# Running counts of the place stage held in one PSUM bank, and the match results in one bank in place of two

## The chip, the cores and the metric

One core of one Trainium2 chip runs the kernel. The metric is the device time of one execution in microseconds (us); lower is better. The engines go by the profile's names: PE is TensorE (PEld its weight loads), DVE is VectorE, ACT is ScalarE, POOL is GpSimd, SP is SyncE.

## The reference

A graph layer with 3125 nodes and 103125 edges. Each edge has a source node and 32 features. For each node the kernel needs the sum, the maximum and the mean of the features of its edges:

```
seg_sum  = segment_sum(edge_attr, row, N);  seg_max = segment_max(edge_attr, row, N)
cnt      = segment_sum(ones, row, N);       seg_mean = seg_sum / maximum(cnt, 1)
seg_max  = where(cnt > 0, seg_max, 0)
h   = relu(concat([seg_sum, seg_max, seg_mean, u]) @ W1 + b1)
out = layernorm(x + h @ W2 + b2)
```

The edges arrive in an order that has nothing to do with `row` (the input is sorted by the other end of the edge), so the kernel first sorts the edges' rows by node in device memory, then runs segmented scans over the sorted rows, and then fetches one row per node.

## The kernel before, in words

The edges are cut into tiles of 128 and batches of 8 tiles (`BT`): 100 full batches, numbered 0 to 99, and a short batch of 6 tiles at the end. Ten batches make a group (`GB`). The batches form three parts (batches 0 to 19, 20 to 79, 80 to 100), and each part is sorted by itself. A node number (the key) is split into a high number (95 values, `HI`) and a low number (33 values, `LO`).

**Count stage** (L653, L820 to L827). For each batch of a part DVE writes one-hot rows of the keys and PE sums them into a histogram; from that DVE makes the start of each node's range.

**Place stage**, one batch at a time. Each edge's place in the sorted order is a base (what the running counts say for its key) plus its rank among equal keys of its own tile. The steps for batch b:
- DVE writes the one-hots `hot` of the batch (L823, L827); this is done one batch ahead, inside the work of batch b-1.
- PE `turn_batch` (L664, L670): eight small products give the counts per tile (`steps_p`), then eight transposes write `hot_tp`.
- ACT `copy_batch` copies `steps_p` (L513) and then `hot_tp` to SBUF as `hot_t` (L518).
- PE `match_batch` (L681, L682): for each tile two products into a quarter of a PSUM bank, the tile's match matrix. Tiles 0 to 3 (h=0) go to bank `match0`, tiles 4 to 7 (h=1) to bank `match1`. Then the sixteen `entry_p` products (L689, L690), which wait for `parts_ready` from DVE.
- ACT `rank_batch` (L529): for each of the eight tiles one activation and one accumulator read give the rank; after each half it raises `rank_ready`.
- DVE `place_batch`: copies the end of the last running counts into `steps` (L852), scans `steps` into `runs` (L855), splits `runs` into two bf16 parts (cast L859, subtraction L861), writes the next batch's one-hots (L823, L827), multiplies `entry_p` by the one-hots (L865), reduces (L868) and adds base and rank to `place` (L873).
- POOL `scatter_group`: eight indirect DMA issues (L438) write the 8 x 128 edge rows to their places. `place` and `rows` have ten slots; `place` of batch b is written only when POOL has retired batch b-10, and POOL retires a batch two batches late (`LAG`).

`runs` is a pair of SBUF buffers, one per parity of b. Each engine runs its program in order; the order of stages is a list written out by hand (`PLAN`), the same for DVE, PE and ACT. POOL has a list of its own (`POOL_PLAN`) and does almost nothing but scatter until the last batch. Between batches DVE, and with it PE and ACT, turn to other stages: after batch 19 the count of part 1, before batch 26 the stage `heads`, before 30 and 34 scan chunks, before 66 the count of part 2, and so on. "A DVE block" below is such a piece of other work between two batches.

After the last scatter POOL issues the indirect fetches (L469, L478), and a pipeline of PE, ACT and DVE computes the output in eight blocks. It uses the two match banks in turn for the hidden layer (L624, L802).

The order on PE around the match products before the change:

```
for h in range(2):
    if not (isinstance(b, int) and b < 1):
        pe.wait_ge(rank_ready, b * 2 + h - 1)
    for t in range(h * BT // 2, min((h + 1) * BT // 2, nt)):
        o = match[h][:, ...]
```

So the products of half h of batch b wait until ACT has read the same half of batch b-1.

Of the kernel before, what the change touches and what calls it, by code (L numbers as in the profile page):

```python
# [27 lines left out]
ALU = mybir.AluOpType  # L28
ACT = mybir.ActivationFunctionType
AX = mybir.AxisListType  # L30

P = 128
# [3 lines left out]
FN = 64  # L36
FR = 2 * FE
HID = 128
LO = 33
HI = P - LO  # L40
# [72 lines left out]
def gnn_kernel(nc, x, src, edges, u, w1, b1, w2, b2, out):  # L113
# [8 lines left out]
    with ExitStack() as ctx:  # L122
        def sb(name, shape, dt=F32):
            return ctx.enter_context(nc.sbuf_tensor(name, shape, dt))
# [37 lines left out]
        starts = sb("starts", [P, NP_, LO])  # L162
        ones_lo = sb("ones_lo", [P, LO])
        steps = sb("steps", [P, 2, LO, SLOT])
        runs = sb("runs", [P, 2, LO, SLOT])
        part1 = sb("part1", [P, 2, LO, SLOT], BF16)
        part2 = sb("part2", [P, 2, LO, SLOT], BF16)
        picked = sb("picked", [P, BT, LO])
# [68 lines left out]
        rstd = sb("rstd", [NODE_P, NODE_J])  # L237

        hot_tp = bank("hot_tp", BF16)
        match = [bank(f"match{k}") for k in range(2)]  # L240
        steps_p = bank("steps_p")
        entry_p = bank("entry_p")
        misc_p = bank("misc_p")
        cap_p = bank("cap_p")
        const_p = bank("const_p")
        ramp_p = const_p[:, 0:HI]
        keep_p = const_p[:, P:P + LO * SLOT]

# [258 lines left out]
        def _(act):  # L507
# [13 lines left out]
            def rank_batch(b, par, nt=BT):  # L521


                if not (isinstance(b, int) and b < 2):
                    act.wait_ge(place_ready, b - 1)
                for h in range(2):
                    act.wait_ge(match_ready, b * 2 + h + 1)
                    for t in range(h * BT // 2, min((h + 1) * BT // 2, nt)):
                        ins = nc.scalar.activation(rank_of[:, par, t, :], match[h][:, (t % (BT // 2)) * P:(t % (BT // 2) + 1) * P],  # L529
                                                   ACT.Relu, accum_out=rank[:, par, t:t + 1])  # L530
                    ins.then_inc(rank_ready, 1)

# [33 lines left out]
            for step in PLAN:  # L566
                if step[0] == "count":
                    s = step[1]
                    if s == 0:
                        copy_batch(0, 0)  # L570
                    act.wait_ge(table_ready, s + 1)
                    act.dma_start(ends_d[s].rearrange("(p n) -> p n", p=HI), ends[0:HI, :]).then_inc(table_out, 16)
                    act.dma_start(counts_d[s].rearrange("(p n) -> p n", p=HI), hist[0:HI, :]).then_inc(table_out, 16)
                elif step[0] == "load":
                    s = step[1]
                    act.wait_ge(const_ready, 2)
                    act.wait_ge(table_out, 32 * (s + 1))
                    act.dma_start(end_n[0:NODE_P, s, :], by_partition(ends_d[s][0:N_NODES])).then_inc(table_in, 16)
                    act.dma_start(cnt_n[0:NODE_P, s, :], by_partition(counts_d[s][0:N_NODES])).then_inc(table_in, 16)
                elif step[0] == "place":  # L580
                    def pair(b0, short_next=False):
                        for par in range(2):
                            rank_batch(b0 + par, par)
                            copy_batch(b0 + par + 1, 1 - par, RT if short_next and par else BT)
                    first_b, last_b = 2 * step[1], 2 * step[2]
                    if first_b == 0:
                        pair(0)
                        first_b = 2
                    short = last_b == N_BATCH
                    with act.Fori(first_b, last_b - 2 * short, 2) as b:  # L590
                        pair(b)
                    if short:
                        pair(N_BATCH - 2, short_next=True)
                elif step[0] == "rest":
                    rank_batch(N_BATCH, 0, RT)
                    act.wait_ge(bias_p, 2)
                    nc.scalar.activation(bias1[:, :], match[0][:, 200:201], ACT.Identity, bias=b1_s[:, 0:1]).then_inc(h_ready, 1)
                elif step[0] == "scan":
                    s, c = step[1], step[2]
                    k = FIRST_CHUNK[s] + c  # L600
                    a, b = CHUNKS[s][c]
                    act.wait_ge(scanned, k + 1)
                    act.dma_start(scanned_d[s][0:P * M[s], :].rearrange("(p m) f -> p (m f)", p=P)[:, a * FR:b * FR],
                                  rs[:, k % 2, 0:b - a, :].rearrange("p a b -> p (a b)")).then_inc(rs_out[k % 2], 16)
                elif step[0] == "mend":
                    s = step[1]
                    act.wait_ge(mend_done, s + 1)
                    act.dma_start(scanned_d[s][P * M[s] + 1:P * M[s] + 1 + P, :], mended[:, s, :]).then_inc(mend_out, 16)
                elif step[0] == "carry" and step[1] == 0:

                    act.wait_ge(const_ready, 2)
                    act.dma_start(sorted_d[NP_ - 1][P * M[NP_ - 1] - PAD:P * M[NP_ - 1], :],
                                  ramp32[0:PAD, 0:FE]).then_inc(pad_out, 16)
# [3 lines left out]
            for k in range(NB + 3):  # L617
                if 0 <= k - 1 < NB:
                    q = k - 1
                    n = (blocks[q][1] - blocks[q][0]) * NODE_P  # L620
                    act.wait_ge(h_p, q + 1)
                    if q >= 2:
                        act.wait_ge(y_p, q - 1)
                    nc.scalar.activation(ht[:, q % 2, 0:n], match[q % 2][:, 0:n], ACT.Relu,  # L624
                                         bias=bias1[:, 0:1]).then_inc(h_ready, 1)
                if k < NB:
                    a, b = blocks[k]
# [17 lines left out]
        def _(pe):  # L645
# [27 lines left out]
            def match_batch(b, par, nt=BT):  # L673

                pe.wait_ge(hot_t_ready, b + 1)
                for h in range(2):
                    if not (isinstance(b, int) and b < 1):
                        pe.wait_ge(rank_ready, b * 2 + h - 1)
                    for t in range(h * BT // 2, min((h + 1) * BT // 2, nt)):
                        o = match[h][:, (t % (BT // 2)) * P:(t % (BT // 2) + 1) * P]  # L680
                        nc.tensor.matmul(o, hot_t[:, par, t, :], hot_t[:, par, t, :], start=True, stop=False)  # L681
                        ins = nc.tensor.matmul(o, ident_b[:, :], before[:, :], start=False, stop=True)  # L682
                    ins.then_inc(match_ready, 1)
# [10 lines left out]
            for step in PLAN:  # L694
# [42 lines left out]
                elif step[0] == "rest":  # L737
                    match_batch(N_BATCH, 0, RT)
                    pe.wait_ge(w_loaded, 96)
                    pe.wait_ge(rank_ready, N_BATCH * 2 + 2)  # L740
                    nc.tensor.matmul(match[0][:, 200:201], w1_u[:, :], u_s[:, :], start=True, stop=True).then_inc(bias_p, 1)
                    nc.tensor.matmul(match[0][0:NODE_P, 128:128 + FN], one_row[:, 0:NODE_P], b2_s[:, :],
                                     start=True, stop=True).then_inc(bias_p, 1)
                elif step[0] == "heads":
                    s = step[1]
# [38 lines left out]
            for k in range(NB + 2):  # L784
# [11 lines left out]
                if 1 <= k <= NB:  # L796
                    q = k - 1
                    n = (blocks[q][1] - blocks[q][0]) * NODE_P
                    pe.wait_ge(ft_ready, q + 1)
                    if q >= 2:  # L800
                        pe.wait_ge(h_ready, q)
                    nc.tensor.matmul(match[q % 2][:, 0:n], w1_s[:, :], ft[:, q % 2, 0:n],  # L802
                                     start=True, stop=True).then_inc(h_p, 1)
                if k < NB:
                    a, b = blocks[k]
# [11 lines left out]
        def _(dve):  # L817
# [29 lines left out]
            def place_batch(b, par, slot, n0, nt=BT, nxt=BT, ring_used=True):  # L847
# [1 line left out]

                dve.wait_ge(steps_ready, b + 1)  # L850
                dve.wait_ge(dve_step, n0)
                v.tensor_copy(steps[0:HI, par, :, 0], runs[0:HI, 1 - par, :, SLOT - 1]).then_inc(dve_step, 1)  # L852
                dve.wait_ge(dve_step, n0 + 1)
                flat = lambda a: a[0:HI, par, :, :].rearrange("p a b -> p (a b)")
                v.tensor_tensor_scan(flat(runs), keep_p[0:HI, :], flat(steps), 0.0, ALU.mult, ALU.add).then_inc(dve_step, 1)  # L855
                dve.wait_ge(dve_step, n0 + 2)
                if not (isinstance(b, int) and b < 2):
                    dve.wait_ge(entry_ready, b - 1)
                v.tensor_copy(flat(part1), flat(runs)).then_inc(dve_step, 1)  # L859
                dve.wait_ge(dve_step, n0 + 3)  # L860
                v.tensor_tensor(flat(part2), flat(runs), flat(part1), ALU.subtract).then_inc(parts_ready, 1)  # L861
                if nxt:
                    hot_batch(b + 1, 1 - par, nxt)
                dve.wait_ge(entry_ready, b + 1)
# [61 lines left out]
            for step in PLAN:  # L926
# [38 lines left out]
                elif step[0] == "place":  # L965
                    q, q_last = step[1], step[2]
                    if q % HALF == 0 and q // HALF in FIRST_GROUP:

                        st.inc(v.tensor_copy(runs[0:HI, 1, :, SLOT - 1], starts[0:HI, FIRST_GROUP.index(q // HALF), :]))

                    def place_pair(g, k, n0, short_next=False):

# [150 lines left out]
                elif step[0] == "residual":  # L1123
# [3 lines left out]
                    dve.wait_ge(x_loaded, 16)  # L1127

                    st.inc(v.tensor_tensor(x_s[:, :, :], x_s[:, :, :],
                                           match[0][0:NODE_P, 128:128 + FN].unsqueeze(1).to_broadcast([NODE_P, NODE_J, FN]),  # L1130
                                           ALU.add))
                    st.inc(v.tensor_reduce(w2_mean[:, :], w2_s[:, :], AX.X, ALU.add))
                    st.wait(dve)
# [82 lines left out]
```

## Time and profile before

| what | value |
|---|---|
| median of 3 runs | 1180.85 us (1180.33 to 1181.16) |
| the profiled execution's own time | 1178.61 us |
| its span, first to last instruction | 1176.8 us |
| busy: PE, DVE, ACT, POOL | 586.0, 768.6, 390.5, 877.8 us |
| mean granted TensorE clock | 0.559 of full speed |

Busy time is the sum over the instructions of an engine. The chain that ended last is followed back from the last instruction: at each step to what released it, or to the instruction before it on its engine. In the timeline a number in brackets is how long the engine stood idle before the instruction, and what ended that. A wait of POOL's sequencer for a semaphore is shown as POOLq.

### The profile page before, as it was taken

The numbers are of one execution on the slowest core, as the hardware profiler recorded it, in microseconds if no ns is written. First come the engines' busy times: TensorE is split into PE (matmuls) and PEld (weight loads), VectorE is DVE, ScalarE is ACT, GpSimd is POOL, SyncE is SP. The second block draws the span as 40 slices with busy tenths as digits, with TensorE's granted clock in tenths as the row PEclk, the third lists the DMA queues.
The fourth block names the chain that finished last, engine by engine and source line by source line (L and its number), as shares of the span: only waits on it lengthen the run. The fifth ranks groups of instructions, "written<-read, shape, count | busy, mean of one in ns | idle before, by whom it ended". The sixth has DMA issues, their size and how long they took to land.

```text
span 1176.8 us, 20277 instructions
## 1 busy us (share of the span) xinstructions
PE 586.0 (50%) x5866; PEld 504.7 (43%) x5869; DVE 768.6 (65%) x2019; ACT 390.5 (33%) x1891; POOL 877.8 (75%) x913
## 2 busy tenths in 40 slices
PE   6877566665427774444436746544413321600036
PEld 5776455655326764333435716533412221500014
DVE  8778599877897754444339757533349999743913
ACT  6666400243326663333320605433302221400003
POOL 4677777777777777777777777777777777777774
PEclk9987555555565555555555555555555555555559
DMA  2001101030321101011010101101045544003511
GB/s 89 13 13 35 35 13 35 15 124 14 125 72 66 35 13 38 13 35 35 13 35 15 35 13 35 36 13 35 14 169 214 234 165 155 17 12 115 211 28 46
DMA packets 37709, 71.47 MB, mean 61 GB/s; under 512 B 17319, under 2 KB 31552, under 8 KB 35746
## 3 DMA queue, kind: packets, MB, share of 16 engines
q1 hardware_dynamic: 6370, 28.50, 7.2%
q0 software_dynamic: 28288, 15.81, 5.7%
q10 hardware_dynamic: 3008, 26.67, 5.6%
q8 instruction: 16, 0.26, 0.1%
q14 instruction: 27, 0.22, 0.1%
HBM read 30.33 MB, written 40.59 MB: 60 GB/s over the span
## 4 chain that ended last, share of the span: by engine, by line
POOL 66%; issue 24%; DVE 5%; PE 1%; POOLq 1%; DMA 1%; DVEq 1%; ACT 0%
POOL sorted L438 60%; POOL got L478 4%; DVE hot_c L823 3%; POOL feat L478 2%; DVE hot_c L827 1%; PE misc_p L653 1%; DMA sorted<-rows,place 1%; DVEq L940 0%; POOL mended L469 0%; DMA got<-scanned,at_n 0%; DVEq L827 0%; POOLq L450 0%; POOLq L453 0%; POOLq L445 0%; POOLq L444 0%
## 5 line engine op out<-in xcount | busy, mean ns | idle before, releaser
L438 POOL DMA_INDIRECT sorted<-rows,place x806 | 789.1, 979 | 257.1 <-issue 243.9
L529 ACT ACTIVATE rank_of<-match 128x128 bf16<-128x128 f32 x806 | 209.6, 291 | 417.0 <-PE match L682 233.6
L681 PE MATMUL match<-hot_t 128*128 128x128 bf16 x806 | 173.5, 304 | 112.6 <-ACT hot_t L518 112.6
L689 PE MATMUL entry_p<-part,hot_t 95*128 95x33 bf16 x806 | 112.7, 242 | 218.0 <-DVE part L861 218.0
L689 PEld LDWEIGHTS entry_p<-part,hot_t 95*128 95x128 bf16 x806 | 98.4, 126 | 229.2 <-DVE part L861 228.8
L529 ACT ACTIVATION_READ_ACCUMULATOR rank_of<-match 128x1 f32 x806 | 180.0, 223 | 0.0
L682 PE MATMUL match<-before,ident_b 128*128 128x128 bf16 x806 | 176.0, 307 | 0.0
L681 PEld LDWEIGHTS match<-hot_t 128*128 128x128 bf16 x806 | 113.1, 142 | 136.1 <-issue 129.3
L873 DVE TENSOR_TENSOR place<-base,rank 128x8 f32 (+2 forms) x101 | 17.4, 172 | 198.7 <-POOLq L445 157.0
L518 ACT COPY hot_t<-hot_tp 128x1024 bf16<-128x1024 bf16 (+1 forms) x101 | 102.0, 1010 | 46.1 <-PE hot_tp L670 45.8
L682 PEld LDWEIGHTS match<-before,ident_b 128*128 128x128 bf16 x806 | 115.9, 144 | 0.8 <-issue 0.6
L690 PE MATMUL entry_p<-part,hot_t 95*128 95x33 bf16 x806 | 112.9, 242 | 0.0
L653 PE MATMUL misc_p<-hot_c 128*95 128x33 bf16 x798 | 82.5, 248 | 51.1 <-DVE hot_c L827 47.9
L670 PE MATMUL hot_tp<-ident_b,hot 128*128 128x128 bf16 x806 | 103.5, 308 | 0.0
L690 PEld LDWEIGHTS entry_p<-part,hot_t 95*128 95x128 bf16 x806 | 100.3, 128 | 0.0
L653 PEld LDWEIGHTS misc_p<-hot_c 128*95 128x95 bf16 x798 | 71.4, 189 | 62.6 <-DVE hot_c L827 37.6
L513 ACT COPY steps<-steps_p 95x264 f32<-95x264 f32 (+1 forms) x101 | 38.0, 377 | 173.4 <-PE steps_p L664 173.0
L823 DVE TENSOR_TENSOR hot_c<-const_p,hi_b 128x760 bf16<-128x760 f32 x100 | 93.2, 938 | 3.2 <-PE misc_p L653 2.3
L823 DVE TENSOR_TENSOR hot<-const_p,hi_b 128x760 bf16<-128x760 f32 (+1 forms) x101 | 94.8, 939 | 0.0
L670 PEld LDWEIGHTS hot_tp<-ident_b,hot 128*128 128x128 bf16 x806 | 84.9, 149 | 0.0
L664 PE MATMUL steps_p<-hot 128*95 128x33 bf16 x806 | 83.6, 271 | 1.1
L855 DVE TENSOR_TENSOR_SCAN runs<-const_p,steps 95x297 f32<-95x297 f32 x101 | 78.0, 772 | 3.5
(172 smaller groups left out, 865.3 us busy)
## 6 DMA issues: line engine op xcount, KB each, us to landing
scanned<-rs ACTq DMA_DIRECT2D x4, 3840.0 KB
sorted<-rows,place POOLq DMA_INDIRECT x806
rows<-in_edge_attr SPq DMA_DIRECT2D x20, 640.0 KB
xs<-sorted SPq DMA_DIRECT2D x4, 1920.0 KB, 15.2
scanned<-rs ACTq DMA_DIRECT2D x2, 2560.0 KB
scanned<-rs ACTq DMA_DIRECT2D x1, 4288.0 KB
xs<-sorted SPq DMA_DIRECT2D x2, 1280.0 KB, 9.0
xs<-sorted SPq DMA_DIRECT2D x1, 2144.0 KB, 8.3
```

What stands on the lines that cost most here:

```text
L438: pool.indirect_dma_start(out=sorted_d[s], out_offset=bass.IndirectOffsetOnAxis(ap=place[0:n, slot, t:t + 1], axis=0), in_=rows[0:n, slot, ...
L518: nc.scalar.copy(hot_t[:, par, 0:nt, :].rearrange("p a b -> p (a b)"), hot_tp[:, 0:nt * P]).then_inc(hot_t_ready, 1)
L529: ins = nc.scalar.activation(rank_of[:, par, t, :], match[h][:, (t % (BT // 2)) * P:(t % (BT // 2) + 1) * P], ACT.Relu, accum_out=rank[:, ...
L653: ins = nc.tensor.matmul(misc_p[0:HI, 0:LO], one_hot[:, par, t, 0:HI], one_hot[:, par, t, HI:P], start=first and t == 0, stop=final and t ...
L664: ins = nc.tensor.matmul(by_tile[:, :, t], hot[:, par, t, 0:HI], hot[:, par, t, HI:P], start=True, stop=True)
L670: ins = nc.tensor.transpose(hot_tp[:, t * P:(t + 1) * P], hot[:, par, t, :], ident_b[:, :])
L681: nc.tensor.matmul(o, hot_t[:, par, t, :], hot_t[:, par, t, :], start=True, stop=False)
L682: ins = nc.tensor.matmul(o, ident_b[:, :], before[:, :], start=False, stop=True)
L689: nc.tensor.matmul(o, hot_t[0:HI, par, t, :], part1[0:HI, par, :, t], start=True, stop=False)
L690: ins = nc.tensor.matmul(o, hot_t[0:HI, par, t, :], part2[0:HI, par, :, t], start=False, stop=True)
L823: ins = v.tensor_tensor(dst[:, 0:nt, 0:HI], ramp_p.unsqueeze(1).to_broadcast([P, nt, HI]), hi_b[:, bass.ds(c, nt)].unsqueeze(2).to_broadca ...
L855: v.tensor_tensor_scan(flat(runs), keep_p[0:HI, :], flat(steps), 0.0, ALU.mult, ALU.add).then_inc(dve_step, 1)
```

## The change

- `runs` moves from two SBUF buffers (by parity) to a single buffer in a PSUM bank, `runs_p`. The copy L852 reads it, the scan L855 writes it, the cast L859 and the subtraction L861 read it, all on DVE. DVE waits for `parts_ready` of the batch before ahead of the scan.
- The banks are eight in all, so the two match banks become one. Both halves of a batch write the same 512 columns of `match`; PE waits for `rank_ready` to reach `b * 2 + h` in place of `b * 2 + h - 1`, that is, the second half waits until ACT has read the first half of the same batch.
- The hidden layer at the end alternates between `match` and `runs_p`, and the bias products and readers that used `match[0]` use `match`.

```diff
-        runs = sb("runs", [P, 2, LO, SLOT])
...
-        match = [bank(f"match{k}") for k in range(2)]
+        match = bank("match")
+        runs_p = bank("runs_p")
+        h_banks = [match, runs_p]
...
+        runs = runs_p[:, 0:LO * SLOT].rearrange("p (l t) -> p l t", t=SLOT)
...
-                        ins = nc.scalar.activation(rank_of[:, par, t, :], match[h][:, (t % (BT // 2)) * P:(t % (BT // 2) + 1) * P],
+                        ins = nc.scalar.activation(rank_of[:, par, t, :], match[:, (t % (BT // 2)) * P:(t % (BT // 2) + 1) * P],
...
-                    if not (isinstance(b, int) and b < 1):
-                        pe.wait_ge(rank_ready, b * 2 + h - 1)
+                    if not (isinstance(b, int) and b * 2 + h < 1):
+                        pe.wait_ge(rank_ready, b * 2 + h)
...
-                        o = match[h][:, (t % (BT // 2)) * P:(t % (BT // 2) + 1) * P]
+                        o = match[:, (t % (BT // 2)) * P:(t % (BT // 2) + 1) * P]
...
-                v.tensor_copy(steps[0:HI, par, :, 0], runs[0:HI, 1 - par, :, SLOT - 1]).then_inc(dve_step, 1)
+                v.tensor_copy(steps[0:HI, par, :, 0], runs[0:HI, :, SLOT - 1]).then_inc(dve_step, 1)
...
-                v.tensor_tensor_scan(flat(runs), keep_p[0:HI, :], flat(steps), 0.0, ALU.mult, ALU.add).then_inc(dve_step, 1)
+                if not (isinstance(b, int) and b < 1):
+                    dve.wait_ge(parts_ready, b)
+                v.tensor_tensor_scan(runs_flat, keep_p[0:HI, :], flat(steps), 0.0, ALU.mult, ALU.add).then_inc(dve_step, 1)
...
-                v.tensor_copy(flat(part1), flat(runs)).then_inc(dve_step, 1)
+                v.tensor_copy(flat(part1), runs_flat).then_inc(dve_step, 1)
...
-                v.tensor_tensor(flat(part2), flat(runs), flat(part1), ALU.subtract).then_inc(parts_ready, 1)
+                v.tensor_tensor(flat(part2), runs_flat, flat(part1), ALU.subtract).then_inc(parts_ready, 1)
```

## Rows read from the trace of the kernel before

**Rows 1.** The page: clock in 40 slices, the last-ending chain, the costliest group.

```profile
PEclk9987555555565555555555555555555555555559
...
POOL 66%; issue 24%; DVE 5%; PE 1%; POOLq 1%; DMA 1%; DVEq 1%; ACT 0%
...
L438 POOL DMA_INDIRECT sorted<-rows,place x806 | 789.1, 979 | 257.1 <-issue 243.9
```

**Rows 2.** Waits of POOL (engine, line, releaser: us in total, times, longest us).

```profile
POOL sorted L438 <- DVE place L873: 12.6, 4, 11.7
```

**Rows 3.** Timeline, seven instructions: placing (DVE) and first scatter (POOL) of single batches.

```profile
32.45 0.17 DVE L873 TENSOR_TENSOR place<-base,rank 128x8 uint32<-128x8 f32 x1
...
33.54 1.14 POOL L438 DMA_INDIRECT sorted<-rows,place  x1 [11.70 <-DVE place L873]
...
142.66 0.17 DVE L873 TENSOR_TENSOR place<-base,rank 128x8 f32 x1 [5.99 <-POOLq L445]
...
227.53 0.17 DVE L873 TENSOR_TENSOR place<-base,rank 128x8 f32 x1 [0.33 <-DVE base L868]
...
239.78 0.96 POOL L438 DMA_INDIRECT sorted<-rows,place  x1 [0.30 <-issue]
...
359.41 0.17 DVE L873 TENSOR_TENSOR place<-base,rank 128x8 f32 x1 [0.33 <-DVE base L868]
...
383.23 0.97 POOL L438 DMA_INDIRECT sorted<-rows,place  x1 [0.30 <-issue]
```

**Rows 4.** Timeline from 56 to 62.1 us, one batch: match, rank, entry, next match.

```profile
56.29 0.55 DVE L859 CAST part<-runs 95x297 bf16<-95x297 f32 x1
56.53 0.29 PE L681 MATMUL match<-hot_t 128*128 128x128 bf16 x1 [1.18 <-ACT hot_t L518]
...
56.88 0.47 DVE L861 TENSOR_TENSOR part<-runs,part 95x297 bf16<-95x297 f32 x1
...
57.04 1.15 POOL L438 DMA_INDIRECT sorted<-rows,place  x1 [0.30 <-issue]
...
57.60 0.28 ACT L529 ACTIVATE rank_of<-match 128x128 bf16<-128x128 f32 x1 [1.20 <-PE match L682]
...
58.21 0.25 PE L689 MATMUL entry_p<-part,hot_t 95*128 95x33 bf16 x1
...
58.52 0.22 ACT L529 ACTIVATION_READ_ACCUMULATOR rank_of<-match 128x1 f32 x1
...
58.61 0.29 ACT L529 ACTIVATE rank_of<-match 128x128 bf16<-128x128 f32 x1
...
60.94 1.01 ACT L518 COPY hot_t<-hot_tp 128x1024 bf16<-128x1024 bf16 x1 [0.48 <-PE hot_tp L670]
...
62.08 0.29 PE L681 MATMUL match<-hot_t 128*128 128x128 bf16 x1 [1.18 <-ACT hot_t L518]
```

**Rows 5.** Two operations of DVE: L859 (ns min/median/max), L865 (busy us, mean ns).

```profile
L859 DVE CAST part<-runs x101: 310/315/552, 29.4 to 1016.8; 95x297 bf16<-95x297 f32 x101
...
L865 DVE TENSOR_TENSOR picked<-entry_p,hot 128x264 f32<-128x264 f32 x100 | 43.2, 432 | 51.2 <-PE entry_p L690 48.1
```

**Rows 6.** Timeline in three batches that follow a DVE block (batches 20, 26, 34).

```profile
224.51 0.28 ACT L529 ACTIVATE rank_of<-match 128x128 bf16<-128x128 f32 x1 [85.99 <-DMA counts<-hist]
...
277.69 0.22 PE L689 MATMUL entry_p<-part,hot_t 95*128 95x33 bf16 x1 [3.42 <-DVE part L861]
...
356.98 0.22 PE L689 MATMUL entry_p<-part,hot_t 95*128 95x33 bf16 x1 [0.51 <-DVE part L861]
```

**Rows 7.** Line L438, all 806 instructions: duration ns min/median/max.

```profile
L438 POOL DMA_INDIRECT sorted<-rows,place x806: 963/967/1725, 33.5 to 1068.3; - x162
```

**Rows 8.** Waits from 1010 us to the end (us in total, times, longest us).

```profile
DVE mended L1121 <- issue: 26.6, 1, 26.6
```

**Rows 9.** Timeline, placing of batches 12 and 13, at the higher clock for a part.

```profile
98.07 0.17 DVE L873 TENSOR_TENSOR place<-base,rank 128x8 f32 x1 [0.33 <-DVE base L868]
...
102.84 0.17 DVE L873 TENSOR_TENSOR place<-base,rank 128x8 f32 x1 [0.33 <-DVE base L868]
```

More of the change, by code:

```diff
@@ L596, in _ @@
                     act.wait_ge(bias_p, 2)
-                    nc.scalar.activation(bias1[:, :], match[0][:, 200:201], ACT.Identity, bias=b1_s[:, 0:1]).then_inc(h_ready, 1)
+                    nc.scalar.activation(bias1[:, :], match[:, 200:201], ACT.Identity, bias=b1_s[:, 0:1]).then_inc(h_ready, 1)
                 elif step[0] == "scan":
@@ L623, in _ @@
                         act.wait_ge(y_p, q - 1)
-                    nc.scalar.activation(ht[:, q % 2, 0:n], match[q % 2][:, 0:n], ACT.Relu,
+                    nc.scalar.activation(ht[:, q % 2, 0:n], h_banks[q % 2][:, 0:n], ACT.Relu,
                                          bias=bias1[:, 0:1]).then_inc(h_ready, 1)
@@ L740, in _ @@
                     pe.wait_ge(rank_ready, N_BATCH * 2 + 2)
-                    nc.tensor.matmul(match[0][:, 200:201], w1_u[:, :], u_s[:, :], start=True, stop=True).then_inc(bias_p, 1)
-                    nc.tensor.matmul(match[0][0:NODE_P, 128:128 + FN], one_row[:, 0:NODE_P], b2_s[:, :],
+                    nc.tensor.matmul(match[:, 200:201], w1_u[:, :], u_s[:, :], start=True, stop=True).then_inc(bias_p, 1)
+                    nc.tensor.matmul(match[0:NODE_P, 128:128 + FN], one_row[:, 0:NODE_P], b2_s[:, :],
                                      start=True, stop=True).then_inc(bias_p, 1)
@@ L801, in _ @@
                         pe.wait_ge(h_ready, q)
-                    nc.tensor.matmul(match[q % 2][:, 0:n], w1_s[:, :], ft[:, q % 2, 0:n],
+                    nc.tensor.matmul(h_banks[q % 2][:, 0:n], w1_s[:, :], ft[:, q % 2, 0:n],
                                      start=True, stop=True).then_inc(h_p, 1)
@@ L851, in place_batch @@
                 dve.wait_ge(dve_step, n0)
-                v.tensor_copy(steps[0:HI, par, :, 0], runs[0:HI, 1 - par, :, SLOT - 1]).then_inc(dve_step, 1)
+                v.tensor_copy(steps[0:HI, par, :, 0], runs[0:HI, :, SLOT - 1]).then_inc(dve_step, 1)
                 dve.wait_ge(dve_step, n0 + 1)
+                runs_flat = runs_p[0:HI, 0:LO * SLOT]
                 flat = lambda a: a[0:HI, par, :, :].rearrange("p a b -> p (a b)")
-                v.tensor_tensor_scan(flat(runs), keep_p[0:HI, :], flat(steps), 0.0, ALU.mult, ALU.add).then_inc(dve_step, 1)
+                if not (isinstance(b, int) and b < 1):
+                    dve.wait_ge(parts_ready, b)
+                v.tensor_tensor_scan(runs_flat, keep_p[0:HI, :], flat(steps), 0.0, ALU.mult, ALU.add).then_inc(dve_step, 1)
                 dve.wait_ge(dve_step, n0 + 2)
@@ L967, in _ @@
                     if q % HALF == 0 and q // HALF in FIRST_GROUP:
-                        st.inc(v.tensor_copy(runs[0:HI, 1, :, SLOT - 1], starts[0:HI, FIRST_GROUP.index(q // HALF), :]))
+                        st.inc(v.tensor_copy(runs[0:HI, :, SLOT - 1], starts[0:HI, FIRST_GROUP.index(q // HALF), :]))
                     def place_pair(g, k, n0, short_next=False):
@@ L1129, in _ @@
                     st.inc(v.tensor_tensor(x_s[:, :, :], x_s[:, :, :],
-                                           match[0][0:NODE_P, 128:128 + FN].unsqueeze(1).to_broadcast([NODE_P, NODE_J, FN]),
+                                           match[0:NODE_P, 128:128 + FN].unsqueeze(1).to_broadcast([NODE_P, NODE_J, FN]),
                                            ALU.add))
```

## The prediction

> **What bounds the kernel now.** I read the page first. Its chain of what ended last runs through POOL for 66% of the span, with 24% "issue", and through DVE for 5% [rows 1]. The issue time is 243.9 us of small gaps, about 0.3 us in front of each of 806 scatters [rows 1], and POOL's own waits show only one real one, 11.7 us, for the first batch to be placed [rows 2]. So from the first scatter on the time is that of a POOL that never starves: one batch costs it about 10.17 us (8 x (0.967 + 0.305)), whatever the other engines do, as long as places are ready ahead of it.
>
> Third, I laid the placing times (L873) beside the first scatter of each batch. Between two blocks of other DVE work the batches are placed every 5.5 us ("catching up"), until the ring of ten slots is full and DVE is about 87 us ahead. A DVE block then eats that lead. The thinnest places are batch 20, behind the count of part 1 (placed 227.53, scattered from 239.78: 12.3 us ahead, 1.1 us of it the least distance that batch 0 shows: 32.45 to 33.54), and batch 34 (359.41 and 383.23: 23.8 us) [rows 3]. Later blocks find more; batch 96 has 21 us behind a ring full at batch 89, with only seven batches between. The question is thus what the change does to the catching-up period, and what to POOL's instruction.
>
> Fourth, one such period [rows 4]. It is a loop of PE and ACT: match products from 56.53, entry products from 58.21, then the next batch's counts and transposes, ACT's copy of `hot_t` from 60.94 for 1.01 us, next match at 62.08: 5.55 us. DVE is not in it: its subtraction L861 ends at 57.35, 0.86 us ahead of the entry products. Sixteen match products in 1.68 us are 0.105 us each, TensorE's lower level of 1.2 GHz, though the clock row shows 9 in that slice [rows 1]; I go by the starts.
>
> **Part 1: one match bank.** The products of the second half, which now start at 57.35 (eight times 0.107 after 56.53), must wait until ACT has read the first half. ACT begins at 57.60 and its fourth accumulator read ends at 58.52 + 0.22 = 58.74. From ACT's end to PE's next product the copy of `hot_t` shows 0.13 us (60.94 + 1.01 to 62.08). The second half starts at 58.87: 1.52 us later [rows 4]. Behind PE's waiting product stand the entry products, the next counts and the transposes, and behind these ACT's copies and the next match: all of the loop. ACT reads the second half from 59.94 to 61.1 and is free before the next counts are ready at 61.4, so nothing is added there. Period: 5.55 + 1.52 = 7.07 us. Bounds: 1.26 us if the wait ended where ACT starts its fifth activation (58.61), 1.76 us if PE needed 0.37 us to restart in place of 0.13.
>
> Where the ring is full the period is POOL's 10.17 us and the 1.52 us cost nothing; DVE's wait for a slot covers them.
>
> **Part 2: counts in PSUM.** The cast takes 0.31 us at best and 0.55 when POOL is in its way; read from PSUM I give it 0.47: its neighbour with 264 elements out of PSUM takes 0.43 [rows 5], between 0.31 and 0.55. Copy, subtraction and scan: no row shows them with `runs` in PSUM; -0.1 to +0.2 us together. All that lies on DVE ahead of the entry products, which start 2.4 us after L861's end once they are 1.52 us later; the cover is gone only behind a DVE block, where I count 0.2 us. DVE's added wait for the part before it ended long ago: nothing.
>
> POOL's side: L438 has a median of 967 ns but a mean of 979: 9.7 us in all over 806 [rows 1, 7]. The long ones stand by the cast: that of 57.04 takes 1.15 us, right behind a cast stretched to 0.55 [rows 4]. 53 of the scatters that are under or just behind a cast hold 8.3 us of the 9.7; the rest mostly stand beside the compares of `heads`, which stay. With the cast reading PSUM I take all 8.3 away: 2.7 before batch 20, 1.0 from there to batch 34, 4.6 after. Bounds: 0 and 9.7. The Trainium skill (SBUF — State Buffer, Who interferes with whom) has a reason for this: a Vector copy or cast between two SBUF operands may take the port pair shared with GpSimd as an exclusive lock, and an instruction with at most one SBUF input outside those modes does not.
>
> **The sum**, against the profiled execution:
> - Batch 0 is placed 1.5 us later, at 33.95.
> - Batch 19: 19 periods of 7.07 and 0.4 for the two longer first ones: 168.7 (before 142.66, held by the ring). Four periods of before were near 4.7 us, at the higher clock; I take none.
> - Batch 20: plus the 84.87 us from 142.66 to 227.53 [rows 3], plus 1.5. Here ACT comes to the first half only at 224.51 [rows 6], so the whole wait shows. Placed 255.1, scattered from 256.2. POOL would be ready at 239.78 + 1.5 - 2.7 = 238.6: it starves for 17.6 us, and the kernel is 16.4 us late.
> - Batch 34: before, 131.88 us after batch 20. Added: 11 catching-up periods x 1.52 = 16.7; behind blocks 0.2 in batch 26, where the entry products waited 3.42 us for DVE, and 0.9 and 1.0 in batches 30 and 34, where that wait was 0.51 [rows 6]; 1.0 for one period at the higher clock. Placed 255.1 + 151.6 = 406.7, scattered from 407.8; POOL would be ready at 383.23 + 16.4 - 1.0 = 398.6. It starves for 9.2 us more; now 24.6 us late.
> - From there the ring fills again at 3.1 us a batch, and by the same count no later block empties it. The tail: DVE waits 26.6 us for the last mend [rows 8], and loses some 14 of these.
> - Less 4.6: +20.0 us. 1178.6 + 20.0 = 1198.6. The median of the runs stands 2.2 us above the profiled execution; I forecast 1199.
>
> **The rivals.**
> 1. *The lead covers the wait* (ends faster). Were each period longer by 1.0 us or less, batches 20 and 34 would starve POOL for no more than the 8.3 us that it gets back: batch 20 would be scattered from 224.2 + 21d against 237.1 + d, d being the wait per batch, so idle begins at d = 0.64 and the two sides meet near 1.0. At d = 0.5: 1178.6 + 0.5 - 8.3 = 1170.8. For it: POOL shows no wait at all after batch 0. Against it: the lowest bound, 1.26. Chance 0.10, of which 0.03 within 0.2% of before (about what a measurement of this kernel can tell from no change).
> 2. *The long scatters stay*: they come from something other than the cast's operand, and the 8.3 us are not given back: 1198.6 + 8.3 = 1206.9. For it: many casts overlap scatters that stay at 0.97. Chance 0.12.
> 3. *The clock as before*: the catching-up batches still get the higher level in part. Batches 12 to 13 took 4.77 us so [rows 9]. Four or five such periods at about 1 us less: 1194.2. The clock row shows few such slices, and PE will be less busy than where they were, so chance 0.12. The Trainium skill (TensorE: Matmul & The Clock Gate, A second HAM failure mode: psum-queue depth-cycling) states that short idles between groups of matmuls, as PE cycles through PSUM, make the clock swing between its levels; by that rule the sum stays at 1198.6, by the rows left as they were it is 1194.2.
> 4. That the change does not do what it says: the second half might find its data read already. It can't: ACT's first activation starts 0.25 us after the second half's first product [rows 4]. No chance of its own.
>
> **The numbers.** Forecast 0.66; its own range by the bounds of the wait (31 us per us of wait: -8.1 and +7.4) is 1191 to 1206. Rivals 0.10, 0.12, 0.12. The range of 8 in 10 leaves out rival 1 and the outer ends: 1190 to 1208. Faster 0.07, same 0.03, slower 0.90.
>
> **What would show it.** In the new profile: second-half match products 1.26 to 1.76 us later behind the first half, with idle time of PE put down to ACT rank; catching-up placings about 7.07 us apart, batch 19 near 168; two new POOL waits for DVE place, some 17 us at about 239 and 9 us at about 399; the mean of the scatter near 0.969; the cast at about 0.47 and never stretched. I am wrong if the POOL waits are absent (the lead held), if the period grows by less than 1 us (ACT or PE overlap what I put in series), or if the POOL instruction stays at 979 ns.

## The result and the profile after

The changed kernel takes 1197.28 us (median of 4 runs, 1195.43 to 1198.78) against 1180.59 for the kernel before: a ratio of 1.0132, 95% interval 1.0111 to 1.0153. It is slower by some 16.7 us. The forecast was 1199 in a range of 1190 to 1208. The profiled execution took 1198.46 us, with a span of 1196.5.

First the page of the changed kernel, in the order of [rows 1]: the clock row, the chain that ended last by engine, and the scatter (busy us, mean ns, idle before).

```profile
PEclk9999999999999999999999999999999999999997
...
POOL 42%; issue 18%; PE 17%; DVE 11%; ACT 7%; DMA 2%; DVEq 1%; POOLq 1%; ACTq 0%
...
L440 POOL DMA_INDIRECT sorted<-rows,place x806 | 782.9, 971 | 280.4 <-issue 241.1
```

POOL falls from 66% to 42% of the chain, and PE (1% to 17%) and ACT (0% to 7%) are on it now: for part of the span the places come too late. The scatters themselves became shorter, 782.9 us where they had 789.1. The clock row must be read with care, as in [rows 1]: it shows 9 almost throughout, yet the match products below start 0.107 us apart (70.38 to 71.02 in six steps), which is 128 columns at 1.2 GHz. The record's first change of the clock stands at 1161.4 us, 35 us before the end, and up to there the row says 9.

The waits, in the form of [rows 2] (us in total, times, longest us), POOL's and the new one of PE:

```profile
POOL sorted L440 <- DVE place L878: 38.7, 13, 14.9
...
PE match L683 <- ACT rank_of L531: 213.2, 101, 33.1
```

PE waits for ACT's ranks in every one of the 101 batches. POOL's real waits grew from 12.6 to 38.7 us. Where they are is seen in the timeline, batch 19 and then batches 20 and 34 (compare [rows 3]):

```profile
166.47 0.17 DVE L878 TENSOR_TENSOR place<-base,rank 128x8 f32 x1 [0.33 <-DVE base L873]
...
252.38 0.17 DVE L878 TENSOR_TENSOR place<-base,rank 128x8 f32 x1 [0.33 <-DVE base L873]
...
253.44 0.97 POOL L440 DMA_INDIRECT sorted<-rows,place  x1 [14.94 <-DVE place L878]
...
402.30 0.17 DVE L878 TENSOR_TENSOR place<-base,rank 128x8 f32 x1 [0.33 <-DVE base L873]
...
403.26 0.97 POOL L440 DMA_INDIRECT sorted<-rows,place  x1 [7.63 <-DVE place L878]
```

And one catching-up batch of PE and ACT, the counterpart of [rows 4]:

```profile
70.30 0.29 PE L683 MATMUL match<-hot_t 128*128 128x128 bf16 x1 [1.18 <-ACT hot_t L520]
70.38 0.31 PE L684 MATMUL match<-before,ident_b 128*128 128x128 bf16 x1
...
71.02 0.31 PE L684 MATMUL match<-before,ident_b 128*128 128x128 bf16 x1
...
71.37 0.28 ACT L531 ACTIVATE rank_of<-match 128x128 bf16<-128x128 f32 x1 [1.20 <-PE match L684]
...
72.30 0.22 ACT L531 ACTIVATION_READ_ACCUMULATOR rank_of<-match 128x1 f32 x1
...
72.57 0.29 PE L683 MATMUL match<-hot_t 128*128 128x128 bf16 x1 [1.24 <-ACT rank_of L531]
...
73.40 0.25 PE L691 MATMUL entry_p<-part,hot_t 95*128 95x33 bf16 x1
```

In the kernel before, the second half of the batch of [rows 4] began here:

```profile
57.35 0.31 PE L681 MATMUL match<-hot_t 128*128 128x128 bf16 x1
```

The second half starts 2.27 us after the first; before it was 0.82. ACT's fourth read ends at 72.52, and PE's product begins 0.05 us later. Placings are 6.97 us apart (median of the first 19 periods), where they were 5.55.

The cast and the scan with PSUM operands, ns min/median/max:

```profile
L864 DVE CAST part<-runs_p x101: 462/466/468, 29.4 to 1044.9; 95x297 bf16<-95x297 f32 x101
...
L860 DVE TENSOR_TENSOR_SCAN runs_p<-const_p,steps x101: 778/779/780, 28.6 to 1044.1; 95x297 f32<-95x297 f32 x101
```

The cast is slower than its median of before (315 ns, [rows 5]) but is never stretched: 462 to 468 where it had 310 to 552.

### The profile page after: what moved, and what is told of

Its sections match the earlier page's. It is cut to its first block, busy times and chain, and to the rows that moved or that the text cites. A ratio compares the mean times of both kernels' runs of the same rounds, so it can differ in the third digit from the quotient of the medians.

```text
span 1196.5 us, 20437 instructions
## 1 busy us (share of the span) xinstructions
PE 604.8 (51%) x5869; PEld 508.4 (42%) x5869; DVE 777.6 (65%) x2019; ACT 402.6 (34%) x1891; POOL 871.8 (73%) x913
## 4 chain that ended last, share of the span: by engine, by line
POOL 42%; issue 18%; PE 17%; DVE 11%; ACT 7%; DMA 2%; DVEq 1%; POOLq 1%; ACTq 0%
POOL sorted L440 36%; DVE hot_c L825 4%; PE match L683 4%; ACT rank_of L531 4%; POOL got L480 4%; ACT hot_t L520 3%; PE match L684 3%; PE hot_tp L672 3%; PE steps_p L666 2%; POOL feat L480 2%; DMA sorted<-rows,place 2%; PE entry_p L692 2%; PE entry_p L691 2%; DVE rs L1091 1%; DVE rs L1093 1%
## 5 line engine op out<-in xcount | busy, mean ns | idle before, releaser
L440 POOL DMA_INDIRECT sorted<-rows,place x806 | 782.9, 971 | 280.4 <-issue 241.1
L531 ACT ACTIVATE rank_of<-match 128x128 bf16<-128x128 f32 x806 | 212.3, 278 | 519.9 <-PE match L684 347.1
L683 PE MATMUL match<-hot_t 128*128 128x128 bf16 x806 | 186.9, 307 | 324.8 <-ACT rank_of L531 213.2
L683 PEld LDWEIGHTS match<-hot_t 128*128 128x128 bf16 x806 | 108.4, 139 | 376.7 <-ACT rank_of L531 239.8
L684 PE MATMUL match<-before,ident_b 128*128 128x128 bf16 x806 | 192.1, 313 | 0.0
L531 ACT ACTIVATION_READ_ACCUMULATOR rank_of<-match 128x1 f32 x806 | 166.7, 207 | 0.0
L870 DVE TENSOR_TENSOR picked<-entry_p,hot 128x264 f32<-128x264 f32 (+1 forms) x101 | 43.6, 432 | 181.0 <-PE entry_p L692 180.1
L520 ACT COPY hot_t<-hot_tp 128x1024 bf16<-128x1024 bf16 (+1 forms) x101 | 102.0, 1010 | 48.0 <-PE hot_tp L672 47.5
L691 PEld LDWEIGHTS entry_p<-part,hot_t 95*128 95x128 bf16 x806 | 102.5, 129 | 33.0 <-DVE part L866 33.0
L692 PEld LDWEIGHTS entry_p<-part,hot_t 95*128 95x128 bf16 x806 | 102.0, 130 | 0.0
L860 DVE TENSOR_TENSOR_SCAN runs_p<-const_p,steps 95x297 f32<-95x297 f32 x101 | 78.7, 779 | 7.6 <-DVE steps L854 0.7
L666 PEld LDWEIGHTS steps_p<-hot 128*95 128x95 bf16 x806 | 74.4, 193 | 2.4 <-DVE hot L829 2.3
```

The source lines that it names most:

```text
L440: pool.indirect_dma_start(out=sorted_d[s], out_offset=bass.IndirectOffsetOnAxis(ap=place[0:n, slot, t:t + 1], axis=0), in_=rows[0:n, slot, ...
L520: nc.scalar.copy(hot_t[:, par, 0:nt, :].rearrange("p a b -> p (a b)"), hot_tp[:, 0:nt * P]).then_inc(hot_t_ready, 1)
L531: ins = nc.scalar.activation(rank_of[:, par, t, :], match[:, (t % (BT // 2)) * P:(t % (BT // 2) + 1) * P], ACT.Relu, accum_out=rank[:, par ...
L666: ins = nc.tensor.matmul(by_tile[:, :, t], hot[:, par, t, 0:HI], hot[:, par, t, HI:P], start=True, stop=True)
L691: nc.tensor.matmul(o, hot_t[0:HI, par, t, :], part1[0:HI, par, :, t], start=True, stop=False)
L692: ins = nc.tensor.matmul(o, hot_t[0:HI, par, t, :], part2[0:HI, par, :, t], start=False, stop=True)
```

## The experiments

My theory: the wait for the first half lengthens the loop of PE and ACT by 1.42 us a batch; nothing is lost by it until the lead over POOL is used up; and the counts in PSUM, apart from that, give POOL time back. The rivals: DVE's PSUM operands or the single bank as such cost time; each batch's wait costs a share; the long scatters have another cause. Ratios are to the kernel before, run on the same chip.

**One match bank alone.** The changed kernel with `runs` again in two SBUF buffers:

```diff
+        runs = sb("runs", [P, 2, LO, SLOT])
...
-        runs = runs_p[:, 0:LO * SLOT].rearrange("p (l t) -> p l t", t=SLOT)
...
```

> One half of the change alone: one match bank, running counts left in two SBUF buffers. Theory (the wait of the second half adds 1.42 us to a catching-up period, and the counts in PSUM gave POOL some 8 us back): periods of 7.0 us, starved POOL at batches 20 and 34 as in the changed kernel, and long scatters as before: mean scatter 979 ns, time 1203 to 1208 us. Rival (the slower cast and scan in PSUM had a share in the longer period, POOL got nothing back): 1190 to 1197 us, below the changed kernel.

1198.92 us, ratio 1.016 (1.014 to 1.018). Its period is 6.96 us, and POOL stands idle for 13.9 us at batch 20 and 6.3 at batch 34. So this half alone makes all of the loss; the rival by which DVE's PSUM operands share in the longer period falls. My number was too high by 4 us: the mean scatter is 975 ns, not 979. The scatters that are long beside cast or subtraction add up to 4.1 us here, against 8.3 before; with another period the two engines meet at other moments.

**PSUM counts alone, first try.** Two match banks, the counts in PSUM; the bank they need comes from moving the caps of the scans (`cap_p`) to SBUF:

```diff
...
-        cap_p = bank("cap_p")
+        cap_s = sb("cap_s", [P, MMAX])
...
```

> The other half alone: running counts in PSUM, two match banks, room made by moving the caps of the scans from PSUM to SBUF. Theory: period back at 5.6 us, no starved POOL after batch 0, mean scatter near 969 ns, time 1170 to 1174 us. Rival (PSUM operands on DVE lengthen the catching-up period by themselves): period above 6.3 us and a wait of POOL at batch 20. Rival (the long scatters have another cause): mean scatter 979 ns, time 1179 to 1182 us.

1183.72 us, ratio 1.0024 (1.0010 to 1.0039): slower, where I expected 7 to 10 us less. Period and waits are as the theory has them (5.5 us, one wait of 11.9 us at batch 0), but the mean scatter is 981 ns. Not one scatter beside the cast is long now, apart from the first batch's. 57 others are, 9.6 us in all, and all start inside a scan of L1093, which now reads two tensors in SBUF (`cap_s` and `xs`). The timeline of that kernel:

```profile
299.49 0.29 DVE L1093 TENSOR_TENSOR_SCAN rs<-cap_s,xs 128x80 f32<-128x80 f32 x1
299.60 1.03 POOL L440 DMA_INDIRECT sorted<-rows,place  x1 [0.30 <-issue]
```

**PSUM counts alone, second try.** The same with the caps in PSUM too. They are rebuilt in the counts' bank before each of the eight scan chunks, and the 33 last counts are kept in SBUF meanwhile:

```diff
+                    st.inc(v.tensor_copy(kept[0:HI, :], runs[0:HI, :, SLOT - 1]))
+                    st.wait(dve)
+                    st.inc(v.tensor_scalar(runs_p[:, 0:n], misc_p[:, a:b], 2.0, 1.0, ALU.mult, ALU.subtract))
+                    st.wait(dve)
+                    st.inc(v.tensor_scalar(runs_p[:, 0:n], runs_p[:, 0:n], FMAX, None, ALU.mult))
...
+                    st.inc(v.tensor_copy(runs[0:HI, :, SLOT - 1], kept[0:HI, :]))
```

> Two match banks and counts in PSUM again, but with the caps of the scans also in PSUM: they are rebuilt in the counts' bank before each scan chunk, the 33 last counts kept in SBUF meanwhile. Theory (in the version with caps in SBUF it was the scans with two SBUF operands that held POOL, 57 scatters and 9.6 us): those long scatters vanish, mean scatter near 970 ns, period 5.6 us, time 1171 to 1175 us. Rival (counts in PSUM do not pay by themselves): 1179 us or more.

1173.71 us, ratio 0.9937 (0.9912 to 0.9961). The scatters beside the scans are short again:

```profile
L440 POOL DMA_INDIRECT sorted<-rows,place x806 | 782.8, 971 | 257.2 <-issue 243.5
```

So the second half of the change is worth 0.63%, some 7 us, and it did not need the match bank. This version beats both kernels.

**The cast alone.** The kernel before, with the cast written so that it reads only one tensor in SBUF (the keep mask in PSUM, times zero, plus the counts; the same result):

```diff
-                v.tensor_copy(flat(part1), flat(runs)).then_inc(dve_step, 1)
+                v.scalar_tensor_tensor(flat(part1), keep_p[0:HI, :], 0.0, flat(runs), ALU.mult, ALU.add).then_inc(dve_step, 1)
```

> The kernel before with one instruction changed: the cast of the running counts between two SBUF buffers becomes a multiply by zero and add with the keep mask in PSUM as its first operand, same result. Theory (the cast's form lengthens POOL's scatters): scatter mean falls from 979 to about 970 ns, time 1171 to 1174 us though the instruction takes 0.46 us in place of 0.31 to 0.55. Rival (the subtraction with two SBUF operands is what holds POOL): scatter mean stays at 979 ns, time within 1 us of before.

1176.21 us, ratio 0.9973 (0.9961 to 0.9986): between the two.

```profile
L438 POOL DMA_INDIRECT sorted<-rows,place x806 | 785.4, 974 | 257.2 <-issue 244.5
```

25 scatters are still long, 4.0 us in all, and each starts inside the subtraction L861, which reads counts and first part, two tensors in SBUF. One of them:

```profile
62.92 0.47 DVE L861 TENSOR_TENSOR part<-runs,part 95x297 bf16<-95x297 f32 x1
63.06 1.16 POOL L438 DMA_INDIRECT sorted<-rows,place  x1 [0.30 <-issue]
```

So without the cast's old form 4.3 of the 8.3 us are gone, and with the counts in PSUM all but 0.2. I had put all of it down to the cast. The trace of the kernel before says more: of its 53 long scatters 18 start inside a cast (1.5 us) and 35 inside a subtraction (6.8 us), that of 57.04 in [rows 4] among these. All 53 end 0.82 to 0.85 us after the end of the cast or subtraction in which they start: the scatter loses what is left of that instruction. The cast has a share in the subtraction's part too: 27 of the 35 follow a cast that was stretched (0.37 us and more), and then the next scatter always starts 0.15 or 0.16 us into the subtraction. How much each of the two costs by itself is not shown; the subtraction was not changed alone.

**Hiding the wait.** The changed kernel, with PE's entry products moved between its two match halves:

```diff
                     ins.then_inc(match_ready, 1)
-                pe.wait_ge(parts_ready, b + 1)
...
+                    if h == 0:
+                        entry_batch(b, par, nt)
```

> The changed kernel with PE's entry products of a batch moved between its two match halves, so that they run while ACT reads the first half. Theory (the wait counts because it stands in series in a loop of PE and ACT): 1.0 us of the 1.42 is hidden, period 5.9 to 6.2 us, POOL starves by less than 2 us in all, time 1170 to 1176 us. Rival (a single bank costs by itself, as by collisions of PE writes and ACT reads): period stays near 7 us, time 1190 us or more.

1174.11 us, ratio 0.9953 (0.9938 to 0.9968). From its timeline:

```profile
83.56 0.29 PE L693 MATMUL match<-hot_t 128*128 128x128 bf16 x1 [1.18 <-ACT hot_t L520]
...
84.49 0.22 PE L681 MATMUL entry_p<-part,hot_t 95*128 95x33 bf16 x1
...
85.83 0.29 PE L693 MATMUL match<-hot_t 128*128 128x128 bf16 x1 [0.16 <-ACT rank_of L531]
```

The halves are still 2.27 us apart, but the entry products fill the gap: PE waits 0.16 us, the period is 5.96, batch 20 is placed 4.3 us before its first scatter (1.1 of it the least distance), and POOL has no wait above 0.3 us after batch 0. The second half still starts as soon as ACT has read the first, and nothing else is lost; the rival, a cost of the single bank as such, falls. One reordering turns the change from 1.3% slower to 0.5% faster.

**The same with the counts in SBUF**, by the edit of the first experiment:

> One match bank with PE's entry products between the halves, but the running counts back in SBUF: what PSUM counts are worth where POOL is not starved. Theory: mean scatter back up from 971 to 977 to 979 ns and time 5 to 8 us above the 1174.1 of the version with the counts in PSUM, 1179 to 1182 us. Rival (the gain of that version came from elsewhere): within 2 us of 1174.1.

1181.11 us, ratio 0.9992 (0.9979 to 1.0005), mean scatter 979 ns. Against the version with PSUM counts the scatters take 6.6 us more (788.8 for 782.2 us busy) and the ratio is 0.39% higher, 4.6 us: the share of the PSUM counts, with no match bank in play. And with a single match bank, so ordered, the kernel takes the time of the kernel before.

**The size of the wait.** The kernel before, with idle copies on ACT ahead of the copy of `hot_t`; no bank and no buffer is moved. Four sizes, of which the smallest and the largest ran first:

```diff
+                nc.scalar.copy(pad_s[:, 0:384], hot_tp[:, 0:384])
                 nc.scalar.copy(hot_t[:, par, 0:nt, :].rearrange("p a b -> p (a b)"),
```

> The kernel before with an idle copy of 384 columns on ACT ahead of the copy of hot_t in each batch: some 0.45 us more in the loop of PE and ACT, nothing else touched. Theory (a period's growth costs nothing until the lead of the ring at batch 20 is used up, from 0.9 us on when the scatters stay long): period 6.0 us, no waits of POOL after batch 0, time within 2 us of the kernel before (1179 to 1183 us). Rival (every batch's wait counts): some 100 x 0.45 us or a share of it, 1190 us or more.

> A further size of the delay on ACT: one idle copy of 832 columns, by the two sizes run so far 0.75 us more per batch (period 6.3 us). Theory (the ring's lead covers it): batch 20 is placed at about 237 us, 3 us ahead of need, no wait of POOL above 0.3 us after batch 0, time 1182 to 1185 us. Rival (the cost grows in proportion to the wait): half of the way to the large delay's 1194.2, about 1188 us.

> Two idle copies of 576 columns, 1.08 us more per batch (period 6.6 us). Theory: batch 20 placed at 243 us, POOL starved there by 4 to 5 us and at batch 34 by 1 to 2.5 us, time 6 us below the large delay, 1187 to 1190 us. Rival in proportion to the wait: 1192 us.

> The same with two idle copies of 704 columns, some 1.3 to 1.5 us more per batch, two match banks and counts in SBUF as before. Theory (only the length of the loop matters, not the single bank as such): period near 7 us, POOL starved at batches 20 and 34 by 12 to 18 and 5 to 10 us, time 1196 to 1204 us, as the kernel with one match bank alone (1198.9). Rival (the single bank costs something besides the wait): below 1194 us at the same period.

| columns copied | period, us | starved at 20 and 34, us | time, us | ratio (95%) |
|---|---|---|---|---|
| 384 | 5.93 | 0, 0 | 1183.34 | 1.0013 (1.0000 to 1.0027) |
| 832 | 6.31 | 0, 0 | 1181.31 | 1.0013 (1.0002 to 1.0024) |
| 2 x 576 | 6.63 | 3.2, 0 | 1184.99 | 1.0038 (1.0028 to 1.0047) |
| 2 x 704 | 6.84 | 8.1, 4.0 | 1194.16 | 1.0099 (1.0073 to 1.0124) |
| changed kernel | 6.97 | 14.6, 7.3 | 1197.28 | 1.0132 (1.0111 to 1.0153) |

(Starved is POOL's idle time less the 0.3 us that stands in front of every scatter.) Here is the third size, at batch 20:

```profile
242.44 0.17 DVE L876 TENSOR_TENSOR place<-base,rank 128x8 f32 x1 [0.33 <-DVE base L871]
243.49 0.97 POOL L439 DMA_INDIRECT sorted<-rows,place  x1 [3.47 <-DVE place L876]
```

The cost is no share of the wait: 0.76 us a batch, 76 us over the run, cost 0.1%, and 0.66 us more cost a further 1.2% in the changed kernel, though its scatters are shorter. Even the 0.1% need not be the wait: with the smallest size, 0.3 us above my range, 52 scatters start inside the subtraction in place of 35, and all scatters take 793.2 us, 4.1 more than before. With the second size batch 20 is placed at 236.10 and wanted at 239.27, the 3 us that I had expected. The third came out 2 to 5 us faster than expected: batch 20 lost 3.2 us, not 4 to 5, and batch 34 nothing (placed 0.4 us before it had to be), where I had 1 to 2.5; two of its first 19 periods were 5.7 us, and two more between batches 20 and 34. The largest is below what I expected too, by 2 us. It starves 7.5 us less than one match bank alone: its period is 0.12 us shorter, two of its first 19 were shorter still (6.00 and 6.13), and behind the count its delay lies beside other work (84.45 us from batch 19 to 20, not 85.92). Against that its long scatters hold 3.5 us more. That gives 4.0 us. The profiled executions are 3.1 apart (1200.26 and 1197.17), the medians 4.8, the ratios 0.61% or 7.2 us; the four executions of the delayed kernel lie between 1191.61 and 1197.17, and what the ratio has beyond 4.0 us stays open.

## Why the prediction was right, point by point

- **What bounds the kernel** held: POOL's scatters, and places ready ahead of them. The four delays show it directly: some 0.1% to pay up to a period of 6.3 us, and then the lost lead at batch 20, then at 34.
- **The wait** was forecast at 1.52 us and is 1.42 by the periods (1.45 at the second half's first product): PE starts 0.05 us after ACT's read, not 0.13. Over 19 periods that makes batch 19 at 166.5 in place of 168.7. It stood in series, as forecast.
- **Batch 20** was 252.4 and 253.4 for 255.1 and 256.2; starved 14.6 us for 17.6. **Batch 34** was 402.3 and 403.3 for 406.7 and 407.8; starved 7.3 for 9.2. From there the lead grows by 3.2 us a batch and nothing else starves, as forecast. The kernel was late by 13.7 us at batch 20 and 20.0 at batch 34, for 16.4 and 24.6.
- **POOL's scatters**: the 8.3 us beside cast and subtraction went (0.2 are left), and the time followed. But the cause was only in part the cast: 35 of the 53 scatters, with 6.8 of the 8.3 us, start inside the subtraction, and with the cast rewritten 4.0 us stayed. The total fell only from 789.1 to 782.9: one scatter took 2.40 us beside a long DVE operation of two SBUF tensors (1.73 before), those beside the head compares took 0.3 us more, and the ordinary ones about 1 ns more each. From batch 34 to the last the kernel won back 3.0 us, not 4.6.
- **The sum** fits the profiled pair better than its steps do: forecast +20.0, measured 1198.46 - 1178.61 = +19.9. At the start of the last batch and at the last mend the kernel was 17.1 us late. The other 2.7 came in the last 50 us, where the change only gives the hidden layer other banks. These took 49.3 us in the profiled execution of before, and 51.9 after. The granted clock differs there: before, it stands at the higher level for 23.9 us in one piece, up to 4 us before the end; after, it falls to the lower level at 1161.4 us for 10.2, stands at the higher for 10.2, and falls again. Only one other kernel has such a piece (the delay of 832 columns), and its last stretch took 48.9 us; in the nine others the piece ends after 10 to 17 us, and the stretch took 50.4 to 53.1, also in four that leave this stretch of the program as it was. That fits the clock as the cause, which no experiment set by itself. The medians are 16.7 apart, near the 17.1. So the forecast was 4.6 us too late at batch 34, gave 1.6 us too much back behind it, and its remaining error of 3 us was covered by luck at the end. Adding the whole 2.2 us by which the median stood above one execution would have made it worse; a part of it was added.
- **DVE with PSUM operands**: cast 466 ns for 0.47, scan +7 ns, hidden as forecast.
- **The rivals.** *The lead covers the wait* was right in its mechanism: 0.76 us is covered. But its condition was not met. Its formula had idle time from 0.64 us a batch, for a kernel whose scatters are short already; the delayed kernels, with long ones, show it between 0.76 and 1.08. *The long scatters stay* failed. *The clock as before* failed in this profile: none of the changed kernel's first 19 periods was below 6.89 us. The rule that I set beside it (the Trainium skill, TensorE: Matmul & The Clock Gate, A second HAM failure mode: psum-queue depth-cycling), by which such a loop makes the clock swing, is not what this trace shows: by the products' spacing and the even periods the level stayed the lower one. It did swing in the kernel before (a granted clock of 0.68 from 80 to 120 us).

## What to carry to other kernels

A ring between two engines turns a cost per batch into a threshold. Lay the time at which each item is ready beside the time at which it is wanted, take the smallest lead, add what the full ring held its forerunners back, and divide by the number of items since the ring would last be full with the longer period. Below that a longer period is free, above it each item pays in full. Here, as an estimate from [rows 3] and the period of 5.55 us: batch 20 could be placed at 223.2 and must be at 238.7, 15.5 us over 20 batches since the start, or 0.78 us; the delays show the threshold between 0.76 and 1.08. When a buffer is given up, look at what the engine could do inside the new wait: here sixteen small products already in its program filled most of the gap; the 0.41 us that were left in the period cost nothing, being below the threshold. And count what a saving needs: the good half of this change did not need the bad half, as a bank could be shared with something that is cheap to rebuild.

## What the runs showed of the hardware

Issues of indirect DMAs by POOL (0.967 us each) become longer, by 0.02 to 0.3 us as a rule, when they start inside some operations of DVE, and not inside others of the same length. Long inside: a cast from SBUF to SBUF, a subtraction and scans of two SBUF tensors (9.6 us over 57 scatters when the caps moved to SBUF), and one of 1.82 us:

```profile
1073.45 1.82 DVE L1146 SCALAR_TENSOR_TENSOR x_s<-x_mean,x_s 125x1600 f32<-125x1600 f32 x1
1073.72 2.40 POOL L440 DMA_INDIRECT sorted<-rows,place  x1 [0.30 <-issue]
```

The price is the rest of the DVE operation: this scatter ends 0.85 us after it, that of 57.04 in [rows 4] 0.84, and the 53 of the kernel before 0.82 to 0.85. Not long inside: the same cast, subtraction and scans once the counts or the caps are in PSUM. The Trainium skill (SBUF — State Buffer, Who interferes with whom) states that a Vector instruction with two SBUF inputs contends with a GpSimd instruction that reads SBUF, and one in a 2-port mode with any. Subtraction and scans agree with the first, and the cast with the second: long from SBUF, not once from PSUM.
